# An LSTM and Fourier-FFN block on eight cores: weights loaded into the place of their low parts, the head's elementwise work moved to VectorE, the basis as two tables, the bias by split products

### What is the reference?

```python
def _lstm(input_seq, w, u, bias):          # sequence of 8 steps, 1024 rows, 512 wide
    x_proj = jnp.einsum('sbi,ih->sbh', input_seq, w) + bias
    def step(carry, xp_t):
        h_prev, c_prev = carry
        g = xp_t + h_prev @ u
        gates = jax.nn.sigmoid(g[:, :3 * H]); c_cand = jnp.tanh(g[:, 3 * H:])
        ig, fg, og = (gates[:, :H], gates[:, H:2 * H], gates[:, 2 * H:])
        c = fg * c_prev + ig * c_cand
        h = og * jnp.tanh(c)
        return ((h, c), h)
def _ffn(x, w_freq_real, w_freq_imag, bias):
    y_freq = jnp.einsum('bnd,do->bno', jnp.fft.fft(x, axis=-1), jax.lax.complex(w_freq_real, w_freq_imag))
    return jnp.real(jnp.fft.ifft(y_freq, axis=-1)) + bias
x = x + _layernorm(_lstm(_layernorm(x), w, u, bias))
x = x + _layernorm(_ffn(_layernorm(x), w_freq_real, w_freq_imag, ffn_bias))
```

### Which lines change?

1. No staging of weights: each weight is loaded into the place of its low part (the same bytes under an fp32 name), ScalarE writes the high part, VectorE subtracts in place. Only the last load, u of gate O, still waits (its place holds the fold's temporaries). The two spectrum parts keep a tile each.
2. GpSimd does none of the head's large elementwise work any more: its halves of the weights' low parts and the spectrum's row sums are on VectorE.
3. The basis comes as two tables of 12 bits, high and low; ScalarE copies each. The subtraction for the low part is gone, a second table of 642 KB is loaded.
4. The bias is loaded as four rows, split once, and spread by two float32r products per gate with a selecting left side, all four gates ahead of the first x.
5. The h of step 0 is turned on TensorE, not through HBM. Step 1's x is loaded behind the whole first weight. The order of work on VectorE and ScalarE follows.

Core of the diff:

```diff
-            stage = [sb(f"stage{i}", [P, KC, 512], F32, loading) for i in range(SLOTS)]
+            stage = [sb(f"stage{r}", [P, KC, 512], F32, loading) for r in range(2)]
+            bias_row = sb("bias_row", [4, H], F32, loading)
...
-            w_lo[C] = sb("w_lo_c", [P, KC, H], F32R, input_weights)
+            w_raw[C], w_lo[C] = raw_and_rounded("w_lo_c", [P, KC, H], input_weights)
...
+        def raw_and_rounded(name, shape, where=ctx):
+
+            with ExitStack() as loading_raw:
+                raw = sb(name + "_raw", shape, F32, loading_raw)
+            return raw, sb(name, shape, F32R, where)
...
-        turned_by_dma |= {("h", t) for t in range(T - 1)}
+        turned_by_dma |= {("h", t) for t in range(1, T - 1)}
...
# SyncE, the loads
             load_x(0)
             load(("w", C))
-            load(LOADS[1])
+            load_x(1)
+            load(("w", I))
+            load(("w", O))
+            load_spectrum(0)
             sp.dma_start(edge[0:1], spectrum_edge).then_inc(edge_loaded, 16)
-            for which in LOADS[2:6]:
-                load(which)
-            load(("spectrum", 1))
-            write_blocks("h", 0)
+            load(("w", F))
+            load_spectrum(1)
+            sp.dma_start(t_hi_raw[:], basis_hi).then_inc(basis_hi_loaded, 16)
+            sp.dma_start(t_lo_raw[:], basis_lo).then_inc(basis_lo_loaded, 16)
             load(("u", C))
             load_x(2)
-            read_blocks("h", 0)
             load(("u", I))
+            load(("u", F))
             load_x(3)
-            load(("u", F))
+            load(("u", O))
             write_blocks("x", 2)
-            load(("u", O))
             read_blocks("x", 2)
...
# TensorE
-                pe.matmul(psum[:, SPREAD_BANK[g], :], ones[:], bias_row[:, COLUMN_OF_GATE[g], :], start=True, stop=True
-                          ).then_inc(bias_spread, 1)
+                bank, row = psum[:, SPREAD_BANK[g], :], pick[:, COLUMN_OF_GATE[g], :]
+                pe.matmul(bank, row, bias_hi[:], start=True, stop=False)
+                pe.matmul(bank, row, bias_lo[:], start=False, stop=True).then_inc(bias_spread, 1)
...
-            spread_bias(C)
-            spread_bias(I)
+            for g in SPREAD_ORDER:
+                spread_bias(g)
             pe.wait_ge(ident_ready, 1)
             turn_first_x()
             first_x_part()
-            spread_bias(O)
-            spread_bias(F)
             x_part(1, C)
...
             x_part(1, O)
-            pe.wait_ge(t_lo_ready["dve"], 1)
+            turn_h0()
...
# ScalarE
-            act.copy(t_hi[:], flat(stage_of("basis"))[:, 0:STARTS[-1]]).then_inc(t_hi_ready, 1)
+            act.copy(t_hi[:], t_hi_raw[:]).then_inc(t_hi_ready, 1)
+            act.wait_ge(basis_lo_loaded, 16)
+            act.copy(t_lo[:], t_lo_raw[:]).then_inc(t_lo_ready, 1)
+            h_hi(0)
...
# VectorE
-            weight_lo(("w", I), 1)
-            weight_lo(("w", O), 1)
+            weights_lo(("w", I))
+            weights_lo(("w", O))
+            row_sums(0)
             row_differences(0)
             cell_ic(0)
             col_fold(0)
             col_fold(1)
-            weight_lo(("w", F), 1)
+            weights_lo(("w", F))
             cell_h(0)
-            turn_blocks("h", 0)
             f_lo_part(0)
-            t_lo_part()
             f_lo_part(1)
+            row_sums(1)
+            h_lo(0)
             row_differences(1)
             col_fold(2)
             col_fold(3)
             f_lo_part(2)
             f_lo_part(3)
+            weights_lo(("u", C))
             x_stats(2)
             for j in G_ORDER:
                 g_lo_part(j)
-            h_lo(0)
             x_norm(2)
             turn_blocks("x", 2)
-            weight_lo(("u", C), 1)
+            weights_lo(("u", I))
             m_unfold(0)
             m_lo_part(0)
             m_unfold(1)
-            weight_lo(("u", I), 1)
+            weight_lo(("u", F), 0)
             m_lo_part(1)
             m_unfold(2)
             weight_lo(("u", F), 1)
             m_lo_part(2)
             m_unfold(3)
             m_lo_part(3)
-            weight_lo(("u", O), 1)
+            weights_lo(("u", O))
...
# GpSimd
-            weight_lo(("w", C))
-            weight_lo(("w", I))
-            weight_lo(("w", O))
-            row_sums(0)
-            weight_lo(("w", F))
-            row_sums(1)
-            t_lo_part()
             rstd_x(2)
-            weight_lo(("u", C))
-            weight_lo(("u", I))
-            weight_lo(("u", F))
-            weight_lo(("u", O))
```

More of the change, by code:

```diff
@@ L41, in basis_columns, with build @@
     return spans, starts
-def build(nc, x, w, u, gate_bias, spectrum, spectrum_edge, basis, ffn_bias, blocks_of, out):
+def build(nc, x, w, u, gate_bias, spectrum, spectrum_edge, basis_hi, basis_lo, ffn_bias, blocks_of, out):
     T, B, D = x.shape
@@ L82, in build @@
     U_GATES = [C, I, F, O]
-    LOADS = [("w", C), ("w", I), ("w", O), ("spectrum", 0), ("w", F), "basis", ("spectrum", 1)]
-    LOADS += [("u", g) for g in U_GATES]
-    SLOTS = 3
     WEIGHTS = [("w", g) for g in W_GATES] + [("u", g) for g in U_GATES]
@@ L90, in pieces, with split_count @@
         if load == WEIGHTS[0]:
[L91 to L101, removed]
+            return [slice(k, k + 1) for k in range(KC)]
+        return [slice(0, 2), slice(2, 4)]
+    def split_count(load, piece):
+        return sum(len(pieces(l)) for l in WEIGHTS[:WEIGHTS.index(load)]) + piece + 1
+    ALL_SPLIT = split_count(WEIGHTS[-1], len(pieces(WEIGHTS[-1])) - 1)
     LATE = 5
@@ L153, in build @@
         with ExitStack() as loading:
-            stage = [sb(f"stage{i}", [P, KC, 512], F32, loading) for i in range(SLOTS)]
+            stage = [sb(f"stage{r}", [P, KC, 512], F32, loading) for r in range(2)]
+            bias_row = sb("bias_row", [4, H], F32, loading)
+            bias_hi = sb("bias_hi", [4, H], F32R, loading)
+            bias_lo = sb("bias_lo", [4, H], F32R, loading)
+            pick = sb("pick", [4, 4, P], F32R, loading)
+        with ExitStack() as making_g:
+            g_hi = sb("g_hi", [P, KC, D], F32R, making_g)
+            g_lo = [sb(f"g_lo{j}", [P, D], F32R, making_g) for j in range(KC)]
         xn2 = sb("xn2", [P, D])
@@ L184, in build @@
         sb("fill_late", [P, 3 * KC * H - (2 * LATE_X2 + LATE) * D])
-        w_lo[I] = sb("w_lo_i", [P, KC, H], F32R)
+        w_raw[I], w_lo[I] = raw_and_rounded("w_lo_i", [P, KC, H])
         for g in (O, F):
             w_hi[g] = sb(f"w_hi{g}", [P, KC, H], F32R)
-            w_lo[g] = sb(f"w_lo{g}", [P, KC, H], F32R)
-        u_hi, u_lo = {}, {}
+            w_raw[g], w_lo[g] = raw_and_rounded(f"w_lo{g}", [P, KC, H])
+        u_hi, u_lo, u_raw = {}, {}, {}
         u_hi[C] = sb("u_hi_c", [P, KC, H], F32R)
-        u_lo[C] = sb("u_lo_c", [P, KC, H], F32R)
-        with ExitStack() as making_m:
-            rows_both = sb("rows", [P, 2, 2, D], F32, making_m)
-            rows = [rows_both[:, i] for i in range(2)]
[L196 to L208, removed]
+        u_raw[C], u_lo[C] = raw_and_rounded("u_lo_c", [P, KC, H])
+        for g in (I, F):
+            u_hi[g] = sb(f"u_hi{g}", [P, KC, H], F32R)
+            u_raw[g], u_lo[g] = raw_and_rounded(f"u_lo{g}", [P, KC, H])
+        with ExitStack() as making_f:
+            rows_both = sb("rows", [P, 2, 2, D], F32, making_f)
+            rows = [rows_both[:, i] for i in range(2)]
+            f_tmp = [sb(f"f_tmp{i}", [P, D], F32, making_f) for i in range(2)]
+            edge = sb("edge", [P, 2, D], F32, making_f)
+        u_hi[O] = sb("u_hi_o", [P, KC, H], F32R)
+        u_raw[O], u_lo[O] = raw_and_rounded("u_lo_o", [P, KC, H])
         BLOCK = 32
@@ L244, in build @@
         first_loaded = [sem(f"first_loaded{k}") for k in range(KC)]
-        stage_loaded = [sem(f"stage_loaded{i}") for i in range(SLOTS)]
+        weight_loaded = {load: sem(f"loaded_{load[0]}{load[1]}") for load in WEIGHTS[1:]}
+        spectrum_loaded = [sem(f"spectrum_loaded{r}") for r in range(2)]
+        basis_hi_loaded = sem("basis_hi_loaded")
+        basis_lo_loaded = sem("basis_lo_loaded")
         edge_loaded = sem("edge_loaded")
@@ L248, in build @@
         out_stored = [sem(f"out_stored{t}") for t in range(T)]
-        ones_ready = sem("ones_ready")
+        pick_filled = sem("pick_filled")
+        pick_ready = sem("pick_ready")
+        bias_hi_ready = sem("bias_hi_ready")
+        bias_lo_ready = sem("bias_lo_ready")
         bias_spread = sem("bias_spread")
@@ L302, in build @@
         h_ready = sem("h_ready")
+        h_turned = sem("h_turned")
         h_hi_ready = sem("h_hi_ready")
@@ L349, in build, with wait_loaded @@
         CHUNK_ORDER = [r for pair in range(KC // 2) for r in (pair, pair + KC // 2)]
[L351 to L360, removed]
+        def wait_loaded(eng, load, piece):
+            if load == WEIGHTS[0]:
                 eng.wait_ge(first_loaded[piece], 16)
             else:
[L363 to L376, removed]
```

(142 more changed lines are left out.)

50 lines of the change are left out of this document (25 added, 25 removed).

### What does the profiler show before the change?

The page is one execution under the profiler, slowest core; times in us unless marked ns, Lnnn a source line. Parts: engine busy times, 40 slices in busy tenths (PEclk is TensorE's granted clock), DMA queues, the critical chain, the costliest instruction groups (busy, mean ns, idle before and its releaser), DMA issues.

```text
span 240.7 us, 2771 instructions; the slowest of 8 cores (234.1 to 240.7 us)
## 1 busy us (share of the span) xinstructions
PE 221.8 (92%) x942; PEld 172.6 (72%) x942; DVE 148.4 (62%) x290; ACT 91.9 (38%) x150; POOL 60.0 (25%) x64
## 2 busy tenths in 40 slices
PE   7979999659978999999999999999999999999990
PEld 4454765558845888888888888888888888888870
DVE  3620988929798976578054933790576157325975
ACT  2615556244657321821453306312521460126051
POOL 2301949108244241122200600130021002000244
PEclk9999999999999999999999999999999999999997
DMA  5993372597611213114800243124014202200023
GB/s 123 225 309 129 117 250 94 155 315 260 210 23 49 81 44 122 55 55 133 247 6 0 91 144 118 44 87 131 0 56 144 65 1 89 68 22 0 0 87 131
DMA packets 20994, 25.75 MB, mean 107 GB/s; under 512 B 2034, under 2 KB 12018, under 8 KB 20723
## 3 DMA queue, kind: packets, MB, share of 16 engines
q1 hardware_dynamic: 20690, 25.31, 33.5%
q10 hardware_dynamic: 290, 0.27, 0.3%
HBM read 18.50 MB, written 7.08 MB: 106 GB/s over the span
## 4 chain that ended last, share of the span: by engine, by line
PE 67%; DVE 13%; DMA 8%; ACT 5%; issue 4%; SPq 1%; POOL 0%; DVEq 0%; ACTq 0%
PE psum L519 65%; DMA x_tile<-x 4%; DMA stage<-w 4%; DVE m_lo L1190 2%; DVE w_lo L1018 2%; PE psum L643 2%; ACT u_hi L735 1%; DVE h_tile L1043 1%; DVE u_lo_c L1018 1%; DVE w_lo_i L1018 1%; DVE g_lo L1172 1%; ACT w_hi L735 1%; ACT w_hi_i L735 1%; PE psum L484 1%; SPq L433 1%
## 5 line engine op out<-in xcount | busy, mean ns | idle before, releaser
L1309 POOL TENSOR_TENSOR h_rstd<-h_ve,minus_half 128x1 f32<-128x1 f32 x8 | 4.8, 598 | 92.3 <-DVE h_ve L963 92.3
L519 PE MATMUL psum<-u_lo,left_hi 128*128 128x512 f32 x84 | 23.6, 399 | 2.2 <-DVE u_lo L1018 2.2
L519 PE MATMUL psum<-u_hi,left_hi 128*128 128x512 f32 x84 | 23.4, 397 | 0.3 <-ACT u_hi L735 0.2
L519 PE MATMUL psum<-u_hi,left_lo 128*128 128x512 f32 x84 | 23.0, 395 | 0.0
L1309 POOL TENSOR_TENSOR x_rstd<-x_ve,minus_half 128x1 f32<-128x1 f32 x16 | 13.4, 839 | 32.4 <-DVE x_ve L963 32.4
L519 PEld LDWEIGHTS psum<-u_lo,left_hi 128*128 128x128 f32 x84 | 15.5, 187 | 6.9 <-DVE u_lo L1018 3.0
L1009 DVE TENSOR_TENSOR left_lo<-xn,left_hi 128x512 fp32r<-128x512 f32 x6 | 4.1, 690 | 26.2 <-ACT left_hi L753 26.2
L519 PEld LDWEIGHTS psum<-u_hi,left_hi 128*128 128x128 f32 x84 | 15.6, 187 | 4.8 <-ACT u_hi L735 0.6
L519 PEld LDWEIGHTS psum<-u_hi,left_lo 128*128 128x128 f32 x84 | 15.7, 187 | 3.9
L519 PE MATMUL psum<-w_hi,left_hi 128*128 128x512 f32 x60 | 17.0, 399 | 0.8 <-ACT w_hi L735 0.8
L519 PE MATMUL psum<-w_lo,left_hi 128*128 128x512 f32 x60 | 16.8, 398 | 0.4 <-DVE w_lo L1018 0.4
(11 more groups left out here) (159 smaller groups left out, 488.9 us busy)
## 6 DMA issues: line engine op xcount, KB each, us to landing
stage<-u SPq DMA_DIRECT2D x4, 1024.0 KB, 8.7
stage<-w SPq DMA_DIRECT2D x3, 1024.0 KB, 12.8
stage<-spectrum SPq DMA_DIRECT2D x2, 1024.0 KB, 6.5
x_tile<-x SPq DMA_DIRECT2D x7, 256.0 KB, 3.7
blocks_h<-gate_io SPq DMA_DIRECT2D x7, 256.0 KB, 2.0
gate_c<-blocks_h SPq DMA_DIRECT2D x28, 64.0 KB, 2.0
xn<-blocks_x SPq DMA_DIRECT2D x24, 64.0 KB, 2.2
blocks_x<-xn SPq DMA_DIRECT2D x6, 256.0 KB, 2.0
```

The lines of the kernel that those rows point to most:

```text
L519: return pe.matmul(bank, left, right, start=False, stop=last, skip_group_check=True)
L1309: pool.tensor_tensor(r[:, t, :], ve[:, t, :], minus_half[:], ALU.pow).then_inc(ready, 1)
```

### What were the times without the change?

| quantity | us |
|---|---|
| median of 3 runs (lowest to highest) | 241.2 (239.64 to 242.5) |
| the profiled execution | 242.45 |
| its span, core 0, the slowest | 240.7 |
| spans of the other cores | 234.1 to 239.2 |
| TensorE busy in the span | 221.8 (92%) |
| VectorE / ScalarE / GpSimd busy | 148.4 / 91.9 / 60.0 |

### Faster or slower?

Faster: a run takes 5.6% less time than it did.

The changed kernel takes 227.84 us (median of 4 runs, 227.66 to 228.17) against 241.69 us: a ratio of 0.9441, 95% interval 0.9378 to 0.9504, or 13.85 us less. Executions in which one die ran slower at a lower granted clock are left out of every comparison; of the kernel with the bias products put back this leaves one.

What follows compares the result with a forecast made beforehand. TensorE's own products bound the kernel from 75.65 us almost to the end; savings of 3.7, 1, 2 and 2.5 us start that run some 9 us earlier. With a little tail loss, 241.2 becomes 233.0 us, range 228.5 to 238.5.

Steps and rivals of the forecast that it cites:

- the bias products: Head: the second pair of bias spreads costs TensorE 3.72 us; moved ahead of the first x, this saves 3.7 us.
- The step that failed first: Head, VectorE beside GpSimd: stretched pieces, about 15 us of excess, offset the added work, so VectorE ends no fuller.
- the 11 us of added work: Head, VectorE: seven 128x1024 weight halves, a smaller one and two row sums taken over, less 0.7 us for the basis.
- the wait for f: Head: TensorE idles 2.27 us for f; the change was to save 1 us of it.
- the wait for G: Head: TensorE idles 3.14 us for G's low parts, behind late x of step 2; 2 us saved.
- u's low parts: Waits near 70 to 75 us; with the late VectorE chain 2.5 us saved, a new stall on h included.
- The second step: From 75.65 us almost to the end: TensorE's own products, left as they are; only their start moves, some 9 us earlier.
- Loads freed from the splits: Head: loads no longer wait for splits, so step 2's x and u weights land before needed; one more 642 KB table.
- The way to be slower: Head: VectorE, alone, becomes the single chain and TensorE idles longer; near 245 us without contention won back; slower 0.06.
- the loss forecast for the tail: Tail: a little of the gain lost again, no separate size given, within the step from 241.2 to 233 us.

### Why was the prediction wrong: right causes, one priced at nothing, and a term that was not there?

The prediction was 233.0 us with a range of 228.5 to 238.5; the kernel took 227.84 us, 13.85 us less than before instead of 8.2. The direction and the causes named were right.

**Main cause of the outcome: in the head, VectorE no longer stands still behind GpSimd.** With GpSimd's halves of the weights and row sums put back alone, the kernel took 235.87 us, 8.0 us more, where the whole change gained 13.85. With GpSimd doing useless subtractions of the same sizes beside it, all real work kept on VectorE and nobody waiting for them, it took 237.8 to 238.8 us. In these runs a 255-column subtraction of VectorE that takes 0.41 us took 2.6 and 2.1 us and ended 0.3 us after the GpSimd instruction that had begun before it. The Trainium skill, "SBUF — State Buffer", sections "Who interferes with whom" and "SBUF: two separate sides", says that a VectorE instruction with two SBUF inputs contends with a GpSimd instruction that reads SBUF, and that the one that starts later blocks fully for the whole instruction. By that rule, the traces agree: 3.42 us for a 1024-column piece beside GpSimd, 1.2 us alone.

**The step that failed first: the contention was counted as a wash.** The prediction saw the stretched pieces (2.90 us where 0.68 is usual, some 15 us in all), set the 11 us of added work against them, and concluded that VectorE would end no fuller. That is true and beside the point: VectorE's busy time barely changed (148.4 to 143.5 us). What counted was where the excess lay: at 23 to 42 us, on weights, the spectrum and h, which everything up to the first G product follows. VectorE's timeline and then GpSimd's, kernel before, core 0:

```profile
23.90 2.57 DVE L1018 TENSOR_TENSOR w_lo_i<-stage,w_hi_i 128x1024 fp32r<-128x1024 f32 x1 [6.61 <-ACT w_hi_i L735]
26.39 3.42 DVE L1018 TENSOR_TENSOR w_lo<-stage,w_hi 128x1024 fp32r<-128x1024 f32 x1
29.74 2.88 DVE L1143 TENSOR_TENSOR rows<-stage 128x512 f32<-128x512 f32 x1
...
36.81 2.05 DVE L1018 TENSOR_TENSOR w_lo<-stage,w_hi 128x1024 fp32r<-128x1024 f32 x1 [1.51 <-ACT w_hi L735]
38.79 2.88 DVE L1043 TENSOR_TENSOR h_tile<-gate_io,gate_c 128x512 f32<-128x512 f32 x1
```

```profile
23.00 2.38 POOL L1330 TENSOR_TENSOR w_lo_i<-stage,w_hi_i 128x1024 fp32r<-128x1024 f32 x1 [10.84 <-ACT w_hi_i L735]
25.38 3.36 POOL L1330 TENSOR_TENSOR w_lo<-stage,w_hi 128x1024 fp32r<-128x1024 f32 x1
28.70 3.37 POOL L1346 TENSOR_TENSOR rows<-stage 128x1024 f32<-128x1024 f32 x1
35.39 2.39 POOL L1330 TENSOR_TENSOR w_lo<-stage,w_hi 128x1024 fp32r<-128x1024 f32 x1 [3.31 <-ACT w_hi L735]
38.38 2.74 POOL L1346 TENSOR_TENSOR rows<-stage 128x1024 f32<-128x1024 f32 x1 [0.60 <-DMA stage<-spectrum]
```

Each of the five pieces of VectorE ends 0.5 to 1.1 us after the GpSimd instruction beside it. All five stand in the old chain of waits; together they take 13.8 us where 5.0 us is usual. Not all of these 8.8 us can be gained, since TensorE's own products then set the pace: in the changed kernel it works without a wait from 15.6 to 39.2 us. The sum had 4.7 us up to the first G product, 3.7 for the bias products and 1 for the wait for f; it measured 9.6 us on the slowest core and 7.2 us on the median of the eight cores. Behind it the sum had 4.5 us, 2 for the wait for G and 2.5 for u's low parts; 2.1 and 0.2 us came. The errors have opposite signs, so that the head as a whole (9.2 us in the sum, 11.7 and 7.4 us measured) came out no further off is in part luck. The old split was no good trade even in its own terms: GpSimd took 2.4 us for a half that VectorE does in 1.2 us.

**The second step: TensorE's run after the head was left as it was.** The prediction took these products as untouched. Their stretch went from 143.2 to 140.5 us, though they are the same, because in the new layout M and the weights start at multiples of 64 bytes and no longer 32 bytes past one. With a 32-byte tile put ahead of them and nothing else changed, the stretch was 143.2 us again and the kernel took 231.15 us, which lies inside the predicted range; 227.84 us lies below it. Neither the change nor the prediction aimed at this: that part of the gain is luck.

**The bias products: about right.** They were priced at 3.7 us; with them put back alone the kernel took 231.06 us (one execution), 3.2 us more. Part of it was the rate: behind them four of TensorE's products took 1.87 us on the slowest core, where its full clock came only at 25.6 us, and 0.92 us from then on. Up to the turn of step 0's x2 this core lost 3.0 us and the median core 1.3.

**Loads freed from the splits: over-rated as a cause.** The late load of step 2's x was real in the old chain (9.62 us there), but with the loads' waits put back alone the kernel took 229.68 us, only 1.8 us more. The prediction put the late load down to staged loads queued ahead of it. The old chain names something else just before it, the store of the turned h of step 0, which SyncE had to issue first and which came late behind VectorE's stretched pieces (start us, us, what):

```profile
38.79 2.89 DVE h_tile L1043
...
41.70 0.73 DVE gate_io L987
...
42.45 0.33 SPq L395
```

With the loads' waits put back alone, h of step 0 stayed on TensorE and VectorE's pieces stayed short. Once the splits themselves come early, loads that wait for them come early enough.

**The way to be slower: real but small.** The prediction feared that VectorE, now alone, would become the single chain of the head. VectorE does stand 2.5 us waiting for the turned h of step 0 with folds queued behind it; TensorE lost 0.96 us waiting for f because of it, and 1.83 us for G's low parts, which now stand behind 2.36 us of u's. That wait shrank by 1.3 us where the sum had 2. And the loss forecast for the tail was not there: 12.8 us from the last turn to the end before, 12.9 after.

**The account.** The single parts sum to more than the gain (8.0 + 1.8 + 3.2 + 3.3 us), so they overlap. The first three undone together cost 9.5 us (237.37 us); with the 3.3 us of the 32-byte shift that is 12.8 of 13.85 us, an estimate, as these were not undone in one run. What the rest, about 1 us, hangs on is not shown: what was kept in all runs (the turn of h on TensorE, the two basis tables, the order of work) was not undone by itself, and with the three undone the median core ends the head 2.1 us later than in the kernel before, the slowest 2.6 us earlier. The time is that of the slowest core, and the change also drew the cores together. In the traced execution of the kernel before, the two cores whose products still came at half rate up to 25.7 and 26.0 us reached the first G product last, both at 44.72 us, the other six at 39.7 to 42.8 us; in the changed kernel all eight are at full rate by 18.9 us and reach it at 33.8 to 35.2 us. How much of the gain on the slowest core is this rate was not tested by itself.

### What carries over to other kernels?

Splitting elementwise work between VectorE and GpSimd can be worse than leaving it all to VectorE: look in the timeline for VectorE instructions several times their usual length that end just after a GpSimd instruction, and ask whether the stretched ones lie on the chain, not whether the busy sums balance. When a change moves tiles about, compare the pace of a stretch in which nothing waits; if it differs, look at where the operands start, and try the tiles that TensorE streams at multiples of 64 bytes (here 1.9% faster than 32 bytes past one). A wait that stands in the chain need not be worth its length: undoing it alone (1.8 us here, where the chain showed 9.6) shows what stands right behind it.

### What did the runs show of the hardware that was not expected?

Products of float32r with 512 columns came 229 ns apart where the right side started at a multiple of 64 bytes, and 233 ns where it started 32 bytes past one, over 140 us on every core: 4 ns, 1.9% at a granted clock of 1.00. It is not the only thing that sets the pace: on four of the eight cores of the changed kernel the products from about 53 to 73 us also came 233 ns apart, with the same tiles, and 229 ns apart after the turn of x2. What made that stretch slower was not tried and stays open.

The clock column of the kernel before reads 1.00 for core 0 from the start, but its products came 0.43 to 0.47 us apart up to 26 us and 0.23 us apart after it, and its first clock record is at 26.0 us; a missing record reads as full. And after TensorE's wait of 1.83 us for G's low parts the changed kernel's slowest core was at half clock from 46.2 to 49.6 us, by windows (columns: stretch, length, busy time of TensorE, its weight loads, VectorE, ScalarE, GpSimd, granted clock, share of DMA, GB/s):

```profile
45.00:50.00 5.00, 4.93 (x24) 4.63 (x25) 4.96 (x8) 1.26 (x2) 0.05 (x1) 0.66 0.50 194
```

M took 8.27 us there (45.07 to 53.34) against 6.75 us in the kernel before (54.70 to 61.45), though that one had waited longer, 3.14 us. In the same execution of the changed kernel three cores show no such fall of the clock, and M took 6.7 us on them; why the clock fell on the other five stays open.
